# A 3x3 convolution computed by F(2,3) minimal filtering down the rows, in a fused two-layer kernel

**Trace summary.** How to read it: one execution, slowest core, us unless ns; L and a number is a source line. 1 busy time by engine, 2 the same in 40 slices (tenths; PEclk the granted TensorE clock), 3 DMA queues, 4 the chain that set the end, 5 groups by cost and what they waited for, 6 DMA issues and landing times.

```text
span 408.8 us, 6097 instructions; the slowest of 8 cores (397.4 to 408.8 us)
## 1 busy us (share of the span) xinstructions
PE 378.8 (93%) x2236; PEld 375.3 (92%) x2236; DVE 267.1 (65%) x689; ACT 223.6 (55%) x345; POOL 120.0 (29%) x161
## 2 busy tenths in 40 slices
PE   0771999999999999999999999999999999999995
PEld 0761999999999999999999999999999999999995
DVE  4899985758744796548956796659854953383004
ACT  1553884743755636647566646764765751573213
POOL 0044099009100290005600290009300650038000
PEclk9975688888888888889999999999999999999999
DMA  7972121403500044000520040003000030003004
GB/s 191 328 261 88 70 87 73 158 2 132 184 0 2 1 159 159 2 0 2 211 106 0 2 158 2 0 2 138 22 0 0 35 126 1 2 0 157 2 0 159
DMA packets 8526, 30.83 MB, mean 75 GB/s; under 512 B 816, under 2 KB 2224, under 8 KB 8112
## 3 DMA queue, kind: packets, MB, share of 16 engines
q1 hardware_dynamic: 8496, 30.44, 20.9%
HBM read 17.59 MB, written 12.85 MB: 74 GB/s over the span
## 4 chain that ended last, share of the span: by engine, by line
PE 87%; DVE 7%; DMA 2%; ACT 1%; issue 1%; SPq 1%; DVEq 0%
PE conv_ps L944 37%; PE conv_ps L962 16%; PE conv_ps L916 11%; PE gram_ps L844 6%; PE conv_ps L921 5%; PE corner_ps L849 4%; PE gram_ps L857 2%; DMA x_ring<-x 2%; DVE x_ring L619 2%; PE gram_ps L859 1%; PE conv_ps L971 1%; DVE fb_lo L668 1%; PE stat_ps L901 1%; DVE pieces L595 1%; DVE d L696 1%
## 5 line engine op out<-in xcount | busy, mean ns | idle before, releaser
L944 PE MATMUL conv_ps<-h_parts,w_hi 128*128 128x364 f32 (+2 forms) x576 | 151.8, 346 | 0.0
L944 PEld LDWEIGHTS conv_ps<-h_parts,w_hi 128*128 128x128 f32 x576 | 105.8, 200 | 0.0
L336 POOL TENSOR_SCALAR x_ring<-x_ring,u_scale,u_shift 128x196 f32<-128x196 f32 x128 | 95.7, 761 | 26.1 <-DVE fb_lo L668 26.0
L944 PE MATMUL conv_ps<-h_parts,w_lo 128*128 128x364 f32 (+2 forms) x288 | 97.9, 340 | 0.0
L962 PE MATMUL conv_ps<-h_parts,w_both 128*128 128x392 f32 x384 | 73.7, 350 | 0.8 <-DVE h_parts L722 0.8
L962 PEld LDWEIGHTS conv_ps<-h_parts,w_both 128*128 128x128 f32 x384 | 70.3, 196 | 1.5 <-DVE h_parts L722 1.4
L944 PEld LDWEIGHTS conv_ps<-h_parts,w_lo 128*128 128x128 f32 x288 | 57.6, 200 | 0.0
L321 POOL TENSOR_TENSOR u_scale<-scale,ones 128x2 f32<-128x2 f32 x8 | 1.6, 195 | 189.1 <-DVE scale L656 189.1
L448 ACT ACTIVATE z<-conv_ps 128x392 f32<-128x392 f32 x32 | 16.4, 512 | 53.9 <-PE conv_ps L921 35.2
L731 DVE SCALAR_TENSOR_TENSOR x_ring<-z,bn_scale,x_ring 128x392 f32<-128x392 f32 x64 | 39.1, 662 | 8.3 <-ACT z L471 8.3
L471 ACT ACTIVATE z<-conv_ps 128x392 f32<-128x392 f32 x64 | 31.6, 500 | 22.9 <-PE conv_ps L962 17.7
(11 more groups left out here) (111 smaller groups left out, 551.5 us busy)
## 6 DMA issues: line engine op xcount, KB each, us to landing
x_ring<-x SPq DMA_DIRECT2D x14, 784.0 KB, 7.5
out<-x_ring SPq DMA_DIRECT2D x14, 784.0 KB, 3.5
x_ring<-weights SPq DMA_DIRECT2D x1, 2304.0 KB, 20.5
x_ring<-weights SPq DMA_DIRECT2D x2, 1024.0 KB, 16.9
x_ring<-x SPq DMA_DIRECT2D x4, 392.0 KB, 6.4
out<-x_ring SPq DMA_DIRECT2D x4, 392.0 KB, 3.3
const<-consts SPq DMA_DIRECT2D x1, 132.0 KB, 7.8
const<-consts SPq DMA_DIRECT2D x1, 64.0 KB, 5.9
```

The costliest lines, as they stand in the source:

```text
L336: last = nc.gpsimd.tensor_scalar(at[:, j], at[:, j], u_scale[:, n % 2:n % 2 + 1], u_shift[:, n % 2, j:j + 1], ALU.mult, ALU.add)
L944: last = nc.tensor.matmul(to, w2[w][:, k, 3 * dy + dx, m * P:(m + 1) * P], h1[f][:, k, top + dy - 1:bottom + dy - 1, 2 * (left + dx - 1):2 ...
```

**Old kernel.**

| what | value |
|---|---|
| time of three runs | 401.76, 403.68, 411.07 us; median 403.68 us |
| span of the profiled execution (slowest core) | 408.8 us; the cores 397.4 to 408.8 us |
| PE busy | 378.8 us (93%), 2236 matmuls |
| PEld (weight loads) busy | 375.3 us (92%) |
| DVE busy | 267.1 us (65%) |
| ACT busy | 223.6 us (55%) |
| POOL busy | 120.0 us (29%) |
| chain that ended last | PE 87%, of it `conv2` (L944) 37%, `conv3` (L962) 16%, `conv1` (L916, L921) 16%; DVE 7% |
| mean granted TensorE clock, die 0 / die 1 | 0.942 / 0.974 |

**Computes.**

```python
# layer 0, S = 14*14 pixels, C = 1024 channels, per sample
f = gn(x).reshape(B, C, S)                 # 32 groups
d2 = max(sq_i + sq_j - 2 f^T f, 0); D = sqrt(d2) * gauss_dist; D = D / D.sum(axis=1)
M = iterate(D)                             # until the mean change is under 1e-4
x = x + M * gn(x)
# layer 1
h = bn1((conv1x1(gn(x), w1) + 1) ** 2)     # 1024 -> 256 channels
h = bn2((conv3x3(h, w2, padding=1) + 1) ** 2)   # 256 -> 256
h = bn3((conv1x1(h, w3) + 1) ** 2)         # 256 -> 1024
x = x + (h + gn(x))
```

**Patch.** The 3x3 convolution is rewritten by F(2,3) minimal filtering in the row direction. Two output rows come from four input rows through four "points"; for a fixed dx, with weight rows g0, g1, g2 and input rows d0 to d3, the points are d0-d2 with g0, d1+d2 with g0+g1+g2, d2-d1 with g0-g1+g2, and d1-d3 with g2, and the factor 0.5 is applied when the output rows are put together. Taps in dx stay as they were.

- Weights: GpSimd forms the two new weight combinations on the chip (`w2_points_of`). The weights' lo parts are made by VectorE for k = 0 and by GpSimd for k = 1; they grow from 9 to 12 weight matrices for each k. The load of w3 is issued after them.
- Inputs: h1 has a zero row above and below. GpSimd makes the four points (`v_of`, 784 columns for each k), ScalarE their hi part and VectorE their lo part (`v_lo_of`).
- `conv2` runs 144 matmuls a pair with 196 columns (dx = 1) or 182 columns (dx = 0, 2), into two banks for each m with two points in each.
- Outputs: ScalarE copies one point out of PSUM, and VectorE makes the two rows of each tile in four operations (`rows_of`).
- Banks are assigned anew, and the order of the work is changed in the steps of ScalarE, VectorE and TensorE. On TensorE the second Gram matrix of the pair ahead and `sum_rows` now stand in front of the first `conv2` block.

The diff, cut to its core (declarations, the loads' order, ScalarE's step and the rest of VectorE's step are left out):

```diff
@@ -31,6 +31,9 @@
 MC = MID // P
 S1 = S - P
 TAPS = 9
+POINTS = 4
+TILES = SIDE // 2
+HALF = TILES * 2 * SIDE
 SLOTS = 5
 ZB = 4
 BANKS = 4
...
@@ -337,21 +370,65 @@
                                                    u_shift[:, n % 2, j:j + 1], ALU.mult, ALU.add)
                 last.then_inc(u_done, 1)
 
-            def w2_lo_of(k):
+            def w2_points_of(k):
+
+                if k == 0:
+                    pool.wait_ge(w2_loaded, 16)
+                else:
+                    pool.wait_ge(w2_points, 3)
+                for dx in range(3):
+                    at = slice(dx * MID, (dx + 1) * MID)
+                    nc.gpsimd.tensor_tensor(outer_rows[:, at], w2_raw[:, k, 0, at], w2_raw[:, k, 2, at], ALU.add
+                                            ).then_inc(w2_outer, 1)
+                for dx in range(3):
+                    at = slice(dx * MID, (dx + 1) * MID)
+                    pool.wait_ge(w2_outer, 3 * k + dx + 1)
+                    nc.gpsimd.tensor_tensor(all_rows[:, k, at], outer_rows[:, at], w2_raw[:, k, 1, at], ALU.add)
+                    nc.gpsimd.tensor_tensor(w2_raw[:, k, 1, at], outer_rows[:, at], w2_raw[:, k, 1, at], ALU.subtract
+                                            ).then_inc(w2_points, 1)
+
+            def w2_lo_of():
+                k = 1
                 pool.wait_ge(w2_hi, k + 1)
-                nc.gpsimd.tensor_tensor(w2_parts[1][:, k].rearrange("p a o -> p (a o)"), w2_raw[:, k],
-                                        w2_parts[0][:, k].rearrange("p a o -> p (a o)").bitcast(F32), ALU.subtract
-                                        ).then_inc(w2_lo, 1)
+                for lo, raw, hi in ((w2_parts[1][:, k, 0:3], w2_raw[:, k], w2_parts[0][:, k, 0:3]),
+                                    (w2_parts[1][:, k, 3:4], all_rows[:, k:k + 1], w2_parts[0][:, k, 3:4])):
+                    last = nc.gpsimd.tensor_tensor(lo.rearrange("p i d o -> p (i d o)"), raw.rearrange("p i n -> p (i n)"),
+                                                   hi.rearrange("p i d o -> p (i d o)").bitcast(F32), ALU.subtract)
+                last.then_inc(w2_lo[1], 1)
+
+            def v_of(t, k):
+
+                pool.wait_ge(affine[0], 2 * t + k + 1)
+                after(pool, added, CJ * t)
+                if t == 0:
+                    pool.wait_ge(w2_lo[0], 1)
+                    pool.wait_ge(w2_lo[1], 1)
+                    pool.wait_ge(h1_edges, 1)
+                rows = h1[:, k]
+                pairs_of = rows.rearrange("p (y two) c -> p y two c", two=2)
+                nc.gpsimd.tensor_tensor(v_raw[:, k, 2:4].rearrange("p i (y c) -> p y i c", c=ROW),
+                                        pairs_of[:, 0:TILES], pairs_of[:, 1:TILES + 1], ALU.subtract)
+                nc.gpsimd.tensor_tensor(v_raw[:, k, 0].rearrange("p (y c) -> p y c", c=ROW),
+                                        pairs_of[:, 0:TILES, 1], pairs_of[:, 1:TILES + 1, 0], ALU.add)
+                nc.gpsimd.tensor_tensor(v_raw[:, k, 1].rearrange("p (y c) -> p y c", c=ROW),
+                                        pairs_of[:, 1:TILES + 1, 0], pairs_of[:, 0:TILES, 1], ALU.subtract
+                                        ).then_inc(v_made, 1)
 
 
             pool.wait_ge(w1_hi, 1)
             nc.gpsimd.tensor_tensor(w1_parts[1][:, :, :], w1_raw.rearrange("p (j o) -> p j o", j=CJ),
                                     w1_parts[0][:, :, :].bitcast(F32), ALU.subtract).then_inc(w1_lo, 1)
             for k in range(MC):
-                w2_lo_of(k)
+                w2_points_of(k)
+            pool.wait_ge(w2_points, 3 * MC)
+            nc.gpsimd.memset(h1[:, :, 0], 0.0)
+            nc.gpsimd.memset(h1[:, :, SIDE + 1], 0.0).then_inc(h1_edges, 1)
+            w2_lo_of()
             pool.wait_ge(bn_chain, 9)
             u_terms_of(0)
             u_of(0)
+            v_of(0, 0)
+            v_of(0, 1)
             u_of(1)
             pool.wait_ge(w3_hi, 1)
             nc.gpsimd.tensor_tensor(w3_parts[1].rearrange("p k j o -> p (k j o)"), w3_raw,
@@ -360,6 +437,8 @@
             for t in range(1, pairs):
                 u_terms_of(t)
                 u_of(2 * t)
+                v_of(t, 0)
+                v_of(t, 1)
                 u_of(2 * t + 1)
 
         @block.scalar
...
@@ -429,94 +508,62 @@
                 nc.scalar.activation(gain[:, s], gram_ps[s][:, 0:S], ACT.Identity, bias=1.0,
                                      scale=scale[0][:, n // 2 % SLOTS, s:s + 1]).then_inc(gain_done, 1)
 
-            def square(t, layer, m):
-
-                bank, uses = bank_of(layer, m), uses_of(t, layer, m)
+            def square1(t, m):
+
+                bank, uses = bank_of(1, m), uses_of(t, 1, m)
                 act.wait_ge(filled[bank], uses + 1)
-                if t == 0 and layer == 1 and m == 0:
+                if t == 0 and m == 0:
                     act.wait_ge(bn_chain, 9)
-
-                if layer == 1:
-                    after(act, added, CJ * (t - 1) + m + 7)
-                else:
-                    act.wait_ge(h_lo[0], 2 * t + m + 1)
-                if layer == 1:
-                    to = z[:, m].rearrange("p (n s) -> p s n", s=2)
-                    y = conv_ps[bank][:, 0:2 * S].rearrange("p (s n) -> p s n", s=2)
-                else:
-                    to, y = z[:, m], conv_ps[bank][:, 0:2 * S]
-                nc.scalar.activation(to, y, ACT.Square, bias=1.0).then_inc(squared[bank], 1)
+                    act.wait_ge(h1_edges, 1)
+
+                after(act, v_made, 2 * (t - 1) + m + 1)
+                rows = h1[:, m, 1:SIDE + 1].rearrange("p y c -> p (y c)")
+                nc.scalar.activation(rows.rearrange("p (n s) -> p s n", s=2),
+                                     conv_ps[bank][:, 0:2 * S].rearrange("p (s n) -> p s n", s=2),
+                                     ACT.Square, bias=1.0).then_inc(squared[bank], 1)
                 act.wait_ge(squared[bank], uses + 1)
-                col = MC * (layer - 1) + m
-                nc.scalar.activation(z[:, m], z[:, m], ACT.Identity, bias=bn_shift[:, col:col + 1],
-                                     scale=bn_scale[:, col:col + 1]).then_inc(affine[layer - 1], 1)
-
-            def h_hi_of(t, layer, m):
-                act.wait_ge(affine[layer - 1], 2 * t + m + 1)
-
-                if t > 0 and layer == 1:
-                    act.wait_ge(filled[bank_of(2, 1)], uses_of(t - 1, 2, 1) + 1)
-                elif t > 0:
-                    act.wait_ge(filled[bank_of(3, CJ - 1)], uses_of(t - 1, 3, CJ - 1) + 1)
-                nc.scalar.activation(h_parts[:, layer - 1, 0, m], z[:, m], ACT.Copy).then_inc(h_hi[layer - 1], 1)
+                nc.scalar.activation(rows, rows, ACT.Identity, bias=bn_shift[:, m:m + 1],
+                                     scale=bn_scale[:, m:m + 1]).then_inc(affine[0], 1)
+
+            def v_hi_of(t, k):
+
+                act.wait_ge(v_made, 2 * t + k + 1)
+                after(act, points_03, 2 * t)
+                nc.scalar.activation(v_parts[:, k, 0], v_raw[:, k], ACT.Copy).then_inc(v_hi, 1)
+
+            def copy_point_2(t, m):
+
+                act.wait_ge(points_12, 2 * t + m + 1)
+
+                after(act, sums_12, 2 * t + m)
+                nc.scalar.activation(point_2[:, :], points_at(m, 2), ACT.Copy).then_inc(point_2_copied, 1)
+
+            def square2(t, m):
+
+                act.wait_ge(rows_done, 2 * t + m + 1)
+                nc.scalar.activation(z[:, m], z[:, m], ACT.Square, bias=1.0).then_inc(squared_2, 1)
+                act.wait_ge(squared_2, 2 * t + m + 1)
...
@@ -717,10 +819,32 @@
                 nc.vector.tensor_scalar(m1[:, s:s + 1], others, 1.0 / S, rec1[:, s:s + 1], ALU.mult, ALU.mult
                                         ).then_inc(m_done, 1)
 
-            def h_lo_of(t, layer, m):
-                dve.wait_ge(h_hi[layer - 1], 2 * t + m + 1)
-                nc.vector.tensor_tensor(h_parts[:, layer - 1, 1, m], z[:, m], h_parts[:, layer - 1, 0, m].bitcast(F32),
-                                        ALU.subtract).then_inc(h_lo[layer - 1], 1)
+            def v_lo_of(t, k):
+                dve.wait_ge(v_hi, 2 * t + k + 1)
+                nc.vector.tensor_tensor(v_parts[:, k, 1], v_raw[:, k], v_parts[:, k, 0].bitcast(F32), ALU.subtract
+                                        ).then_inc(v_lo, 1)
+
+            def rows_of(t, m):
+
+                y = z[:, m].rearrange("p (y two c) -> p two y c", two=2, c=ROW)
+
+                def tiles(ap):
+                    return ap.rearrange("p (y c) -> p y c", c=ROW)
+
+                dve.wait_ge(point_2_copied, 2 * t + m + 1)
+                nc.vector.tensor_tensor(y[:, 0], tiles(points_at(m, 1)), tiles(point_2[:, :]), ALU.add)
+                nc.vector.tensor_tensor(y[:, 1], tiles(points_at(m, 1)), tiles(point_2[:, :]), ALU.subtract
+                                        ).then_inc(sums_12, 1)
+                dve.wait_ge(sums_12, 2 * t + m + 1)
+                dve.wait_ge(points_03, 2 * t + m + 1)
```

(227 more changed lines are left out.)

113 lines of the change are left out of this document (52 added, 61 removed).

**Outcome.** New time over old: 1.336, so slower.

The changed kernel took 538.77 us (median of four runs, 535.89 to 540.79) against 403.51 us of the kernel before (four runs, 401.76 to 411.07): a ratio of 1.336 with a 95% interval of 1.330 to 1.343. In some executions the cores of one die have a lower granted clock and take a few per cent longer, as in the 411.07 us here, and ratios are those of executions without this. The profiled execution has a span of 536.4 us on its slowest core, 532.2 to 536.4 us over the cores.

The account below looks back on a forecast made before the run. It took TensorE, 93% busy, to bound the kernel, with weight load the new limit in the convolution. 403.7 - 24 + 13 + 5 + 2 = about 399, less perhaps 2 for clock: 397 us, range 384 to 415.

Parts of the forecast that it names:

- strongest case for slower: GpSimd's points collide with VectorE's work, VectorE becomes second limit, each step waits 3 us more: near 418 us; slower 0.25.
- A matmul will be held at its weight load, at 110 ns: 3x3 convolution on TensorE: each matmul needs new weights, so 144 at 110 ns are 15.8 us a pair.
- The aside that the columns alone would give near 100 ns: 3x3 convolution: matmuls of about 187 columns would cost near 100 ns each if columns alone set the price.
- That saves about 3 us a pair: 3x3 convolution: 15.8 us of matmuls replace 18.4 us, saving about 3 us a pair, 24 us in eight.
- TensorE stands 1.9 us in each pair, for the first lo part behind the row sums: Ahead of the first block: VectorE's lo part follows the row-sum operations; about 1.9 us in seven steps, 13 us.
- A little more clock from the lighter load may return 2 us: Whole kernel: the lighter load may give a little more clock, returning 2 us.
- The start costs 5 us, for GpSimd's work ahead of the first block: Start: GpSimd makes weight points, a lo part of 3072 columns and the first input's points; about 5 us of delay.
- the longer chain behind the convolution: Behind the 3x3 convolution: output operations may outlast the work covering them; 0 to 0.5 us a pair, 2 us in all.

**Why the prediction was wrong.**

The prediction was 397 us, a gain of nearly 7 us; measured were 538.8 us, a loss of 135 us. Its strongest case for slower was 418 us.

The main cause: TensorE stands idle several times in each pair to wait for VectorE, the granted clock then falls to half, and the short matmuls that follow (182 or 196 columns, where the kernel before had 338 to 392) don't bring it back. In a middle pair of the changed kernel TensorE stood 6.4 us (61.79 us less 55.38 busy), and 24 us of uninterrupted short matmuls ran at the clock of 0.50, 213 ns apart instead of 113. The 108 short matmuls of a pair behind the longest stand (3.65 us) lose 108 x 0.10 = 10.8 us in this way. With the order of work mended on three engines, and nothing left out, the middle pairs kept the clock at 1.00 and came every 43.85 us, instead of 61.8, and the kernel took 427 us. Of the 137 us between the profiles 110.4 lie in the six middle pairs and 26.3 in the start.

The step that failed is the one on the clock, and with it the list of waits: the prediction let the clock only gain (2 us) and counted one wait a pair. Point by point:

- "A matmul will be held at its weight load, at 110 ns": right in kind, and near in size. At the full clock 432 in a row were 112 ns apart, and with 96 of a pair's 144 cut from 182 to 104 columns the distance at half clock remained 213 ns. That it is the load and not a fixed cost is shown by weights of 68 columns, which were 62 ns apart at the full clock and 113 at half. The Trainium skill (page "TensorE: Matmul & The Clock Gate", section "LDWEIGHTS (loading the stationary operand)") prices a weight load by its columns, at the number of columns divided by 1.2 in ns, which is an estimate of 107 ns for 128. The trace agrees at the full clock and not at half, where 213 ns were measured; the measurement decides. (The aside that the columns alone would give near 100 ns is high: 187 columns against a mean of 356, at 170 ns, give 89.)
- "That saves about 3 us a pair": too much. 144 matmuls at the measured 112 ns are 16.1 us against the 18.4 of before, 2.3 us. And in the kernel with the mended order, at the full clock, a pair was 43.85 us with 1.5 us of stands, so 42.35 us of work against 43.89: 1.5 us saved, half of the term, and the stands that remained ate it up.
- "TensorE stands 1.9 us in each pair, for the first lo part behind the row sums": near, 1.66 us were measured. But it was looked for at one place only, and priced at its own length. VectorE's order puts the second lo part behind the next pair's layer 0 (x1, its product, and clamp, root and damp), whose steps go back and forth between three engines; this made the 3.65 us, and wasn't in the sum. It could have been read from the diff in the same way as the first.
- "A little more clock from the lighter load may return 2 us": this is the step that failed. The clock was taken as a matter of load alone. The granted clock fell with the stands, and the matmuls behind them could not bring it back: its mean in a middle pair went from 1.00 to 0.78.
- "The start costs 5 us, for GpSimd's work ahead of the first block": the place was right and the size wrong; the start cost 26.3 us. The first block of the convolution began at 74.19 us instead of 59.13, 15.1 us later, and its pair then ran at half clock, which made up the other 11.3. GpSimd's lo part of 3072 columns took 11.1 us, where 5.21 us for 2304 columns would give 6.9, and could begin only at 53.17 us, as the hi part from ScalarE wasn't there before. In the changed kernel the points' hi part was ready at 72.2 us and VectorE, held by row sums, took up the lo part 0.8 us later; so nearly all of the 15 us is GpSimd's path. In the version with the mended order it is all of it, and there too the clock was 0.50 from 74 to 112 us.
- The sum itself comes to 399.7, not 399, which changes nothing. For the longer chain behind the convolution it allowed 0 to 0.5 us a pair; in the changed kernel TensorE stands 0.28 us in the third convolution, and with the other stands gone the output rows held it for 1.21 us a pair.
- The case for a slower kernel saw VectorE as a second limit by its load. VectorE was 57% busy; it was its order, not its load, that made TensorE stand.

That short matmuls don't lower the clock by themselves is shown, not argued: 48.5 us of nothing but short matmuls, added at the end of the kernel, kept 1.00. That the work behind a stand decides what it costs is shown by the kernel before with a stand of 4.64 us put into six pairs and of 6.3 us into the first: its wide matmuls (338 to 392 columns) had the clock back within 3 to 6 us, and the time rose by 47 us, 34 of which are the stands themselves. And 12 added matmuls of 392 columns between the short ones brought the clock from 0.50 back to 1.00, where the short ones kept it until the next stand of 2.87 us.

How long a stand has to be is less clear. In the middle pairs of the traces a full clock always fell with a stand of 2.35 us or more; one of 1.66 us was enough in two of six middle pairs of the changed kernel, and one of 1.21 us ahead of wide matmuls left the clock at 1.00 in all of them in the mended kernel. Where a 1.66 us stand was followed by the fall, TensorE was by then 1.4 and 1.8 us into the short matmuls behind it, so these may have a part in the fall as well. No run put wide matmuls behind a stand of this length.

The Trainium skill (same page, section "HAM oscillation — how this bites in real kernels") tells of a kernel whose matmuls come in bursts with waits for DMA between them, each burst beginning at the low clock. The traces agree in kind, with waits for VectorE of 1.66 or 2.35 us, but not every wait did it.

Left open: what in the matmuls' shape or rate brings the clock back, what decides whether a stand of 1.66 us is enough, and why GpSimd's lo part takes longer for each column than before. The forming of the weight points isn't what delays the start directly: GpSimd is done with it at 43 us and then waits 9.63 us for the hi part, as the trace of the changed kernel shows.

```profile
43.32 0.14 POOL L424 MEMSET h<- 128x56 f32 x1
...
53.17 7.73 POOL L395 TENSOR_TENSOR w_lo<-x_ring,w_hi 128x2304 fp32r<-128x2304 f32 x1 [9.63 <-ACT w_hi L632]
60.86 3.37 POOL L395 TENSOR_TENSOR w_lo<-z,w_hi 128x768 fp32r<-128x768 f32 x1
```

**What to carry to other kernels.**

When a change makes matmuls shorter, ask two things beside their number: what sets the distance of two of them (here the weight load, 112 ns at any width from 104 to 196 columns), and what happens to the clock after each wait. Short matmuls kept a full clock for 48 us here but didn't regain a lost one in 34 us, so that behind a wait of 3.65 us another 10.8 us were lost, and a wait of 1.66 us could already be enough. Follow each engine's order through to every operand that TensorE will wait for, not to the first one only. Taking the waits out one by one moves them before it removes them (3.65 us, then 2.35 elsewhere, then 6.83, then 1.21): judge such a repair by the pair's period and the granted clock in each stretch.

**What the hardware showed that was not expected.**

- After a stand of 3.65 us the granted clock stayed at 0.50 through 24 us with TensorE busy the whole time, and in another pair, after one of 1.66 us, through 34 us with TensorE 98% busy; 12 matmuls of 392 columns brought it to 1.00, and so did the first nine or so of the third convolution.
- A weight load of 128x128 holds a float32r matmul to 112 ns at the full clock and 213 ns at half: it scales with the clock and with the weights' columns (62 and 113 ns for 68), and 104, 182 and 196 columns of the other operand cost the same.
- GpSimd took 7.73 us for 2304 columns of a subtraction that took 5.21 us in the kernel before. VectorE worked beside it in both kernels; what slowed it was not tested.
